# Second layer's attention: 64-row score tiles, probabilities turned by VectorE in 32x32 blocks, products in 32-row tiles

## The chip, the cores and the metric

One core of a Trainium2 chip runs the program. The metric is the device time of one execution in microseconds (us), the median over several runs.

## What is computed

Two transformer layers over x of shape (4, 1024, 128). Layer 0 is a causal attention of 16 heads of 8 with a relative bias, then a mixture of experts; layer 1 is the attention below, then two layers of local attention and MLP. Each part stands between a modulated layer norm and a gated sum with x. The change is in this part alone:

```python
q = (x @ Wq).reshape(b, s, 16, 64); k = ...; v = ...      # b = 4, s = 1024, x is 128 wide
scores = (1 / 8) * einsum('bqhd,bkhd->bhqk', q, k)
scores = scores + (-50.0) * triu(ones((s, s)), k=1)       # all keys count, later ones with 50 less
attn = softmax(scores)
out = einsum('bhqk,bkhd->bqhd', attn, v).reshape(b, s, 1024)
return out @ Wr
```

Since the mask only takes 50 off, no block of keys is left out: each query has 1024 keys.

## The kernel before, in words

The program is a row of stages, each a block in which every engine runs its own list, tied by semaphores. `attention(nc, g, 1)` (L885) is the stage in question. Everything is float32; scores are made from values split into a high part in the matmul's reduced float32 (F32R) and the rest.

The work is 64 *jobs*: 4 batches, 8 pairs of heads, and each pair's eight query tiles of 128 in two sets of four (`Plan.TILES_OF`). A job is eight steps, one for each tile and head. `turn` writes a job out for each engine; `turns` (L867) runs the first four jobs written out, 56 in a loop, then the rest. In a step:

- PE makes the scores of one tile and head against 1024 keys (L1136). The contraction is 128 rows: `q_stack` holds the high part of a head in one half of the rows and the low part in the other, `q_turned` the same with the halves exchanged, so that two matmuls of 512 columns a half make all four partial products: four in a step. Two pairs of PSUM banks take them in turn.
- DVE takes the minimum over the keys before the tile's own block (L1210), then in one instruction adds the mask to the rest and carries on the minimum (L1225). Scores are negated, so this is the row's maximum.
- ACT takes the exponential of 1024 elements with the sum beside it (L1326) into `probs`.
- For the job before, PE turns one block of 128 keys for four tiles and two heads by eight transposes (L1147) into two banks; DVE copies one bank (L1233), ACT the other (L1315), and PE multiplies them by `v`, 512 columns, two heads on two column tiles (L1163), summing over the steps in one bank.

One bank, `shared`, serves items in turn (`Plan.items`): six projections of the next pair (L1090, L1094), the inverse sums as rows (L1108), and the output projection of a finished job (L1115), which DVE adds to x (L1260). DVE scales a job's product by the inverse sums (L1276) and subtracts the high parts (L1189), ACT writes high parts (L1294) and values (L1300), POOL exchanges the halves for `q_turned` (L1061). SP loads weights and `h_pair`, the normed input of a batch, once a pair (L1003 on).

Other lines that the rows name: L630, L557 and L574 are layer 0's attention, where matmuls lie on four tiles of the array; L1821 and L1850 are the local attention, with two row tiles and two column tiles; L2350 transposes in the last stage on two row tiles; L2008 is a reduce and L2161 a multiplication in SBUF.

## Time and profile before

| | us |
|---|---|
| median of 3 runs | 4235.03 |
| lowest and highest | 4226.23, 4239.98 |
| profiled execution, its own time | 4225.78 |
| its span | 4223.8 |
| PE matmul busy, of the span | 3724.4 (88%) |
| DVE, ACT, POOL busy | 2953.0 (70%), 2253.0 (53%), 909.7 (22%) |
| mean granted clock of PE | 0.941 |

The span is the time from the first to the last instruction of one profiled execution. Busy time of PE is that in which some matmul is in flight. A granted clock of 1.0 is 2.4 GHz, 0.5 is 1.2 GHz. One execution after the other lies within 0.3%.

### The profile page before, as it was taken

What the parts mean: (1) busy time and instruction counts of PE and PEld (TensorE: products, weight loads), DVE (VectorE), ACT (ScalarE), POOL (GpSimd) and SP (SyncE); (2) the same over time, 40 slices, a digit from 0 to 9 for tenths busy, and PEclk for the clock granted to TensorE, in tenths of its full rate; (3) what the DMA queues carried; (4) which work ended last, traced back from release to release, by engine and by line L of the source; (5) the groups of instructions that cost most, each with busy time, mean ns of one, the idle gap of its engine ahead of it and who ended that gap; (6) DMA issues with size and microseconds to landing.
All of it is one profiled execution on the core that took longest, in us unless ns stands there. A gap on an engine that the chain in (4) does not pass through costs nothing. (4 is left out here: it accounts for less than half of the span.)

```text
span 4223.8 us, 72356 instructions
## 1 busy us (share of the span) xinstructions
PE 3724.4 (88%) x22868; PEld 2437.8 (58%) x22868; DVE 2953.0 (70%) x7572; ACT 2253.0 (53%) x4575; POOL 909.7 (22%) x663
## 2 busy tenths in 40 slices
PE   6799999599969999999999999999858887588877
PEld 3455555388846666666666666666546663366652
DVE  4677776455657777777777777777668885588866
ACT  2355555333346666666666666666446663366643
POOL 0000000000010000000000000000058882388850
PEclk8799999699979999999999999999979999799988
DMA  3100000100000000000000000000000000000000
GB/s 132 51 22 19 22 24 9 36 0 0 0 23 8 16 15 15 15 15 15 7 15 15 15 15 15 15 7 15 1 23 1 1 0 5 23 2 1 0 6 20
DMA packets 44577, 67.57 MB, mean 16 GB/s; under 512 B 8323, under 2 KB 29963, under 8 KB 43724
## 3 DMA queue, kind: packets, MB, share of 16 engines
q1 hardware_dynamic: 44412, 65.54, 4.7%
q8 instruction: 83, 1.36, 0.1%
q14 instruction: 82, 0.67, 0.1%
HBM read 38.20 MB, written 10.53 MB: 12 GB/s over the span
## 5 line engine op out<-in xcount | busy, mean ns | idle before, releaser
L1326 ACT ACTIVATE a_probs<-ps,a_row_min 128x1024 f32<-128x1024 f32 x512 | 571.1, 1115 | 252.1 <-DVE a_row_min L1225 251.9
L1163 PE MATMUL ps<-a_turned,a_v 128*64 128x512 f32 x2048 | 552.1, 617 | 32.2 <-DVE a_out_T L1276 32.2
L1210 DVE TENSOR_REDUCE a_plain_min<-ps 128x1 f32<-128x896 f32 (+6 forms) x448 | 309.4, 691 | 345.8 <-PE ps L1136 330.3
L1315 ACT ACTIVATE a_turned<-ps 128x512 f32<-128x512 f32 x512 | 305.7, 597 | 447.8 <-PE ps L1147 447.0
L1147 PE MATMUL ps<-ident,a_probs 128*128 128x128 f32 x4096 | 530.4, 272 | 2.2 <-ACT a_probs L1326 1.1
L1147 PEld LDWEIGHTS ps<-ident,a_probs 128*128 128x128 f32 x4096 | 477.6, 141 | 76.3 <-DVE a_turned L1233 6.0
L1136 PE MATMUL ps<-a_k_stack,a_q_stack 128*128 128x512 f32 x1024 | 492.3, 481 | 3.5 <-ACT a_probs L1326 3.5
L731 ACT ACTIVATE a_probs_T<-ps 128x512 f32<-128x512 f32 x576 | 312.1, 595 | 251.3 <-PE ps L585 215.4
L1136 PE MATMUL ps<-a_k_stack,a_q_turned 128*128 128x512 f32 x1024 | 404.2, 395 | 0.0
L1225 DVE CUSTOM_DVE_ANT_0 ps<-ps,a_causal_rows,a_plain_min 128x128 f32<-128x128 f32 (+6 forms) x448 | 340.2, 759 | 86.2 <-DVE a_plain_min L1210 86.2
L1233 DVE COPY a_turned<-ps 128x512 f32<-128x512 f32 x512 | 351.5, 687 | 8.4 <-PE ps L1147 8.4
L673 DVE TENSOR_REDUCE a_maxima<-ps 128x1 f32<-128x512 f32 (+3 forms) x512 | 246.5, 503 | 124.2 <-PE ps L557 123.9
L1136 PEld LDWEIGHTS ps<-a_k_stack,a_q_stack 128*128 128x128 f32 x1024 | 194.1, 190 | 215.3 <-issue 187.1
L1061 POOL CAST a_q_turned<-a_q_stack 64x1024 fp32r<-64x1024 f32 x128 | 132.5, 1035 | 561.5 <-DVE a_q_stack L1189 550.8
L1929 ACT ACTIVATE t_probs<-ps,t_row_min 128x192 f32<-128x192 f32 x512 | 208.1, 419 | 72.5 <-DVE t_row_min L2020 68.7
L2020 DVE CUSTOM_DVE_ANT_0 ps<-ps,t_mask 128x192 f32<-128x192 f32 x512 | 167.4, 389 | 104.2 <-PE ps L1821 98.1
L1808 PE MATMUL ps<-t_w_part,t_h_part 128*128 128x512 f32 x612 | 170.3, 425 | 70.2 <-DVE t_h_part L1988 60.7
L1136 PEld LDWEIGHTS ps<-a_k_stack,a_q_turned 128*128 128x128 f32 x1024 | 194.6, 190 | 52.7 <-issue 30.1
L677 DVE CUSTOM_DVE_ANT_0 ps<-ps,near_by_query 128x256 f32<-128x256 f32 (+1 forms) x576 | 208.2, 396 | 20.4 <-PE ps L557 20.4
L557 PE MATMUL ps<-a_k_rows,a_q_rows 24*128 24x512 f32 (+3 forms) x768 | 188.6, 434 | 31.3 <-DVE a_maxima L673 15.5
L1765 POOL TENSOR_TENSOR t_probs<-t_probs,t_inv_sum 128x768 f32<-128x768 f32 x128 | 187.8, 1467 | 117.3 <-DVE t_inv_sum L2027 117.3
L1754 POOL TENSOR_TENSOR t_inv_norm<-t_squared_norm,t_minus_half 128x16 f32<-128x16 f32 x68 | 197.9, 2911 | 1.2 <-DVE t_squared_norm L2013 1.2
(234 smaller groups left out, 7034.1 us busy)
## 6 DMA issues: line engine op xcount, KB each, us to landing
a_h_pair<-hT SPq DMA_DIRECT2D x32, 512.0 KB, 3.1
qk_dram<-pj_part SPq DMA_DIRECT2D x16, 512.0 KB, 3.3
a_q_rows<-qk_dram SPq DMA_DIRECT2D x192, 32.0 KB
a_k_rows<-qk_dram SPq DMA_DIRECT2D x192, 32.0 KB
mirrored<-bias_dram SPq DMA_DIRECT2D x2, 2048.0 KB
a_w_qk<-in_w_qk SPq DMA_DIRECT2D x64, 64.0 KB, 2.5
e_w<-in_w SPq DMA_DIRECT2D x3, 1024.0 KB
x<-in_x_in SPq DMA_DIRECT2D x4, 512.0 KB, 5.8
```

The source lines that it names most:

```text
L673: last = dve.tensor_reduce(m[:, row, h:h + 1], bank[:, col:col + n], AX, ALU.max)
L677: last = dve.tensor_tensor_reduce(out=bank[:, col:col + n], in0=bank[:, col:col + n], in1=g.near_by_query[:, G % 4 * 4 + h, first:first + ...
L731: act.activation(probs_T[(q + s) % 2][:, h, :], key_bank(slot), ACT.Exp).then_inc(probs_done, 1)
L1136: mm = pe.matmul(scores_bank(s)[:, k0:k1], q[:, h, q0:q0 + P], k_stack[n][:, h, k0:k1], start=(m == 0), stop=(m == len(q_stack[n]) - 1))
L1147: mm = pe.transpose(turn_bank[h][:, i * P:(i + 1) * P], probs[(J - 1) % 2][:, h, i, s * P:(s + 1) * P], g.ident[:])
L1163: mm = pe.matmul(out_bank[row:row + rows, off:], v[job // 2 % 2][:, kt, h, :], turned[h][kt % BUFFERS][:, off:], start=(kt < plan.group), ...
L1210: dve.tensor_reduce(plain_min[:, slot:slot + 1], sc[:, 0:plain], AX, ALU.min)\
L1225: dve.tensor_tensor_reduce(out=sc[:, plain:width], in0=sc[:, plain:width], in1=add, scale=1.0, scalar=floor, op0=ALU.add, op1=ALU.min, acc ...
L1233: dve.tensor_copy(turned[0][s % BUFFERS][:, off:], turn_bank[0][:, off:]).then_inc(turned_out[0], 1)
L1315: act.activation(turned[1][s % BUFFERS][:, off:], turn_bank[1][:, off:], ACT.Copy)\
L1326: act.activation(probs[J % 2][:, h, i, 0:width], scores_bank(s)[:, 0:width], ACT.Exp, bias=row_min[:, slot:slot + 1], scale=-1.0, accum_ou ...
L1929: done = act.activation(probs[s][:, j, P - LWIN:], score_of(j), ACT.Exp, bias=row_min[:, s, j:j + 1], scale=-1.0, accum_out=row_sum[:, s, ...
```

## The change

`attention` and `Plan` go; `attention1` takes their place, written out for all jobs without a loop. The jobs are the same number, but a job is now four neighbouring query tiles (0 to 3, or 4 to 7) of both heads of a pair.

PE: a tile's scores of both heads are made together (`scores`). A head's 64 dimensions lie in its own half of the rows, high and low parts in tensors of their own (`q_parts`, `k_parts`), and three partial products are made (high by high, high by low, low by high). There is one set of four score banks, two a head. In the jobs of tiles 0 to 3 the 512 later keys get their 50 by one more matmul a head of a constant (`ones`, `fifty`). The probabilities are not turned by PE. DVE turns each 32 x 32 block in place (`turn`), so that partition 32a + j, column 32b + i holds the probability of query 32a + i and key 32b + j. The product for key block b and query block a is a matmul with 32 rows of values and 128 columns (32 queries of each of four tiles), each a in its own rows of the array and bank, each head in its own 64 columns. Its values must lie in all four groups of partitions, so SP copies `v_own` out to `v_all` by 16 DMAs a pair.

POOL takes over the subtraction of the high part (`low`, from a whole copy that ACT makes), the multiplication by the inverse sums, their widening, and the addition to x. ACT copies the product, the output and the inverse rows out of PSUM.

```diff
-                            for k0 in range(0, width, BANK):
-                                k1 = min(width, k0 + BANK)
-                                for m, q in enumerate(q_stack[n]):
-                                    mm = pe.matmul(scores_bank(s)[:, k0:k1], q[:, h, q0:q0 + P], k_stack[n][:, h, k0:k1],
-                                                   start=(m == 0), stop=(m == len(q_stack[n]) - 1))
-                            mm.then_inc(scores_done, 1)
...
-                                    mm = pe.transpose(turn_bank[h][:, i * P:(i + 1) * P],
-                                                      probs[(J - 1) % 2][:, h, i, s * P:(s + 1) * P], g.ident[:])
...
-                                    mm = pe.matmul(out_bank[row:row + rows, off:], v[job // 2 % 2][:, kt, h, :],
-                                                   turned[h][kt % BUFFERS][:, off:], start=(kt < plan.group),
-                                                   stop=(kt + plan.group >= plan.steps(job)), tile_position=(0, row))
...
+                def spread_values(p):
+                    n = p % 2
+                    sp.wait_ge(v_done, 2 * (p + 1))
+                    if p >= 2:
+                        sp.wait_ge(product_done, 2 * (p - 1))
+                    for a in range(4):
+                        for c in range(4):
+                            sp.dma_start(v_all[n][32 * a:32 * a + 32, :, c, :], v_own[32 * c:32 * c + 32, :, :]).then_inc(v_in[n], 16)
...
+                def low(p, half):
+                    parts = (q_parts, k_parts)[half][p % 2]
+                    for n in range(2):
+                        pool.wait_ge(whole_done, 4 * p + 2 * half + n + 1)
+                        keys = slice(n * BANK, (n + 1) * BANK)
+                        pool.tensor_tensor(parts[1][:, keys], whole[n][:], parts[0][:, keys].bitcast(F32), ALU.subtract)\
+                            .then_inc(lo_done, 1)
...
+            @block.tensor
...
+                def scores(J, w):
+                    n, k = J // 2 % 2, 4 * J + w
+                    if w == 0 and J % 2 == 0:
+                        pe.wait_ge(lo_done, 4 * (J // 2 + 1))
+                    if k:
+                        pe.wait_ge(probs_done, 2 * k)
+                    tile = tile_of(J, w)
+                    plain = plain_half(J)
+                    for c in (plain, 1 - plain):
+                        keys = slice(c * BANK, (c + 1) * BANK)
+                        after = J % 2 == 0 and c == 1
+                        for m, (of_q, of_k) in enumerate(((0, 0), (0, 1), (1, 0))):
+                            for h, own in enumerate(TOP_LOW):
+                                mm = pe.matmul(score_bank(h, c), q_parts[n][of_q][own, tile * P:(tile + 1) * P],
+                                               k_parts[n][of_k][own, keys], start=(m == 0), stop=(m == 2 and not after),
+                                               tile_position=(64 * h, 0))
+                        if after:
+                            for h, own in enumerate(TOP_LOW):
+                                mm = pe.matmul(score_bank(h, c), ones[own, :], fifty[own, :], start=False, stop=True,
+                                               tile_position=(64 * h, 0))
+                        mm.then_inc(scores_done, 1)
+
...
+                def product(J, blocks):
+                    n = J // 2 % 2
+                    for b in blocks:
+                        for h in range(2):
+                            for a in range(4):
+                                rows = slice(32 * a, 32 * a + 32)
+                                mm = pe.matmul(g.ps[64 * h:64 * h + 64, 4 + a, 0:P], v_all[n][rows, b // 4, b % 4, 64 * h:64 * h + 64],
+                                               probs[J % 2][rows, h, :, 32 * b:32 * b + 32], start=(b == 0), stop=(b == BLOCKS - 1),
+                                               tile_position=(32 * a, 64 * h))
+                    if b == BLOCKS - 1:
+                        mm.then_inc(product_done, 1)
...
+                for J in range(JOBS + 3):
+                    for w in range(4):
+                        if job(J):
+                            scores(J, w)
+                        made = preps(J)
+                        if w == 0:
+                            if job(J - 2):
+                                pe.wait_ge(out_taken, J - 1)
+                            if J == 0:
+                                pe.wait_ge(whole_done, 4)
+                                pe.wait_ge(v_done, 2)
+                            if made:
+                                project(*made, 0)
+                                project(*made, 1)
+                            if job(J - 3):
+                                output(J - 3)
+                            if job(J - 1):
+                                rows_of_inv(J - 1)
+                        if w == 1 and made:
+                            if job(J - 3):
+                                pe.wait_ge(y_out, J - 2)
+                            project(*made, 2)
+                        if w == 2 and job(J - 1):
+                            if made:
+                                pe.wait_ge(whole_done, 4 * made[0] + 2 * made[1] + 2)
+                                pe.wait_ge(v_done, 2 * made[0] + made[1] + 1)
+                            if job(J - 3):
+                                pe.wait_ge(y_out, J - 2)
+                            pe.wait_ge(r_out, J)
+                            pe.wait_ge(turned, 8 * J)
+                            pe.wait_ge(v_in[(J - 1) // 2 % 2], 256 * ((J - 1) // 4 + 1))
+                        if w >= 2 and job(J - 1):
+                            product(J - 1, range(16 * (w - 2), 16 * (w - 1)))
+
+            @block.vector
...
+            @block.vector
...
+                def minima(J, w, h):
+                    slot = 8 * (J % 2) + 2 * w + h
+                    k = 4 * J + w
+                    plain = plain_half(J)
+                    dve.wait_ge(scores_done, 2 * k + 1)
+                    dve.tensor_reduce(part_min[:, slot:slot + 1], score_bank(h, plain), AX, ALU.min).then_inc(part_done, 1)
+                    dve.wait_ge(scores_done, 2 * k + 2)
+                    dve.wait_ge(part_done, 2 * k + h + 1)
+                    settle(dve, held)
+                    sc = score_bank(h, 1 - plain)
+                    at = BANK - w * P
+                    dve.tensor_tensor_reduce(out=sc, in0=sc, in1=later[:, at:at + BANK], scale=1.0, scalar=part_min[:, slot:slot + 1],
+                                             op0=ALU.add, op1=ALU.min, accum_out=row_min[:, slot:slot + 1]).then_inc(min_done, 1)
+
+                def turn(J, w, h):
+                    dve.wait_ge(probs_done, 2 * (4 * J + w) + h + 1)
+                    own = probs[J % 2][:, h, w, :]
+                    dve.transpose(own, own).then_inc(turned, 1)
+
+                for J in range(JOBS + 1):
+                    for w in range(4):
+                        if w == 0 and job(J - 1):
+                            dve.wait_ge(probs_done, 8 * J)
+                            if J >= 2:
+                                dve.wait_ge(wide_done, J - 1)
+                            dve.reciprocal(inv_sum[:], row_sum[:, (J - 1) % 2]).then_inc(inv_done, 1)
+                        if job(J):
+                            for h in range(2):
+                                minima(J, w, h)
+                        last = (J, w - 1) if w else (J - 1, 3)
+                        if job(last[0]):
+                            for h in range(2):
+                                turn(*last, h)
+
...
+            @block.scalar
...
+                def exps(J, w, h):
+                    slot = 8 * (J % 2) + 2 * w + h
+                    if w == 0 and h == 0 and J >= 2:
+                        act.wait_ge(product_done, J - 1)
+                        act.wait_ge(inv_done, J - 1)
+                    act.wait_ge(min_done, 2 * (4 * J + w) + h + 1)
+                    act.activation(probs[J % 2][:, h, w, :], g.ps[:, 2 * h:2 * h + 2, :].rearrange("p c n -> p (c n)"), ACT.Exp,
+                                   bias=row_min[:, slot:slot + 1], scale=-1.0,
+                                   accum_out=row_sum[:, J % 2, 2 * w + h:2 * w + h + 1]).then_inc(probs_done, 1)
...
+                for J in range(JOBS + 3):
+                    made = preps(J)
+                    for w in range(4):
+                        if w == 0:
+                            if job(J - 2):
+                                take_out(J - 2)
+                            if made:
+                                high(*made, 0)
+                            if job(J - 3):
+                                take_output(J - 3)
+                        if w == 1 and made:
+                            full(*made, 0)
+                            full(*made, 1)
+                        if job(J):
+                            exps(J, w, 0)
+                            exps(J, w, 1)
+                        if w == 0:
+                            if made:
+                                high(*made, 1)
+                            if job(J - 1):
+                                take_inv(J - 1)
+                        if w == 1 and made:
+                            values(*made)
+
+
+def experts(nc, g):
+
+    EM = EXPERTS * 2
+    CHUNKS = TOKENS // BANK
+    stage_sems = []
```

How the order of the work moves, on the two engines that the prediction speaks of. First PE. In the job written out before the end of the old stage, two steps read (a_k_stack and a_q_stack are the stacked parts, a_turned the turned probabilities, a_h_pair the input of a projection):

```order
L1136 MATMUL ps<-a_k_stack,a_q_stack 128x512
L1136 MATMUL ps<-a_k_stack,a_q_turned 128x512
L1136 MATMUL ps<-a_k_stack,a_q_stack 128x512
L1136 MATMUL ps<-a_k_stack,a_q_turned 128x512
L1147 MATMUL ps<-ident,a_probs 128x128 x8
L1163 MATMUL ps<-a_turned,a_v 64x512 x2
L1108 MATMUL ps<-ident,a_inv_wide 128x128 x4
L1136 MATMUL ps<-a_k_stack,a_q_stack 128x512
L1136 MATMUL ps<-a_k_stack,a_q_turned 128x512
L1136 MATMUL ps<-a_k_stack,a_q_stack 128x512
L1136 MATMUL ps<-a_k_stack,a_q_turned 128x512
```

In the new stage, one whole job of tiles 4 to 7 reads:

```order
L941 MATMUL ps<-a_k_part,a_q_part 128x512 x12
L957 MATMUL ps<-hT,a_w_qk 128x512 x2
L977 MATMUL ps<-a_w_out,a_out_T 128x128 x4
L968 MATMUL ps<-ident,a_inv_wide 128x128 x4
L941 MATMUL ps<-a_k_part,a_q_part 128x512 x12
L962 MATMUL ps<-a_w_v,hT 128x128 x4
L941 MATMUL ps<-a_k_part,a_q_part 128x512 x12
L987 MATMUL ps<-a_probs,a_v_all 64x128 x128
L941 MATMUL ps<-a_k_part,a_q_part 128x512 x12
L987 MATMUL ps<-a_probs,a_v_all 64x128 x128
```

The eight transposes of every step and the pair of 512-column products have become 128 matmuls of 128 columns behind the third and the fourth tile's scores (their operands stand as one row); the projections and the output stand behind the first tile's.

On DVE, two steps before (ISA is the masked minimum and the read of its result):

```order
L1210 TENSOR_REDUCE a_plain_min<-ps 128x1
L1225 ISA ps,a_row_min<-ps,a_causal_rows,a_plain_min 128x512
L1225 ISA a_row_min 128x1
L1233 COPY a_turned<-ps 128x512
L1210 TENSOR_REDUCE a_plain_min<-ps 128x1
L1225 ISA ps,a_row_min<-ps,a_causal_rows,a_plain_min 128x512
L1225 ISA a_row_min 128x1
L1233 COPY a_turned<-ps 128x512
```

And one tile after:

```order
L1043 TENSOR_REDUCE a_part_min<-ps 128x1
L1049 ISA ps,a_row_min<-ps,a_later,a_part_min 128x512
L1049 ISA a_row_min 128x1
L1043 TENSOR_REDUCE a_part_min<-ps 128x1
L1049 ISA ps,a_row_min<-ps,a_later,a_part_min 128x512
L1049 ISA a_row_min 128x1
L1055 STREAM_TRANSPOSE a_probs<-a_probs 128x1024 x2
L1043 TENSOR_REDUCE a_part_min<-ps 128x1
```

The copy of a turned bank has gone from behind each minimum; two transposes of the tile before stand behind the minima of a tile's two heads.

## Rows read from the trace of the kernel before

**Rows 1.** Stretch, length, busy us of PE, PEld, DVE, ACT, POOL (records), clock, DMA.
```profile
1208.00:3017.00 1809.00, 1769.39 (x9574) 1099.40 (x9573) 1313.27 (x2470) 1118.54 (x1899) 159.14 (x186) 1.00 0.04 14
1177.00:1208.00 31.00, 12.21 (x26) 5.56 (x25) 5.51 (x8) 6.11 (x10) 7.12 (x8) 0.50 0.08 26
3017.00:3041.00 24.00, 21.96 (x134) 12.14 (x132) 10.03 (x18) 7.53 (x14) 0.00 (x0) 1.00 0.00 0
```

**Rows 2.** Groups by line and shape, 1500 to 3000 us: busy, mean ns, idle before.
```profile
L1233 DVE COPY a_turned<-ps 128x512 f32<-128x512 f32 x422 | 289.7, 687 | 0.0
L1315 ACT ACTIVATE a_turned<-ps 128x512 f32<-128x512 f32 x422 | 252.0, 597 | 364.6 <-PE ps L1147 364.0
```

**Rows 3.** Timeline, 2002 to 2014 us: start, duration, engine, operation, idle before.
```profile
2005.24 1.16 PE L1115 MATMUL ps<-a_w_out,a_out_T 128*128 128x128 f32 x8
...
2009.55 0.48 PE L1136 MATMUL ps<-a_k_stack,a_q_stack 128*128 128x512 f32 x1
...
2010.33 0.39 PE L1136 MATMUL ps<-a_k_stack,a_q_turned 128*128 128x512 f32 x1
...
2010.56 1.03 PE L1147 MATMUL ps<-ident,a_probs 128*128 128x128 f32 x8
2010.76 0.69 DVE L1210 TENSOR_REDUCE a_plain_min<-ps 128x1 f32<-128x512 f32 x1 [1.16 <-PE ps L1136]
...
2011.53 1.08 PE L1163 MATMUL ps<-a_turned,a_v 128*64 128x512 f32 x4
...
2011.64 0.76 DVE L1225 CUSTOM_DVE_ANT_0 ps<-ps,a_causal_rows,a_plain_min 128x512 f32<-128x512 f32 x1 [0.19 <-DVE a_plain_min L1210]
2012.32 0.14 DVE L1225 DVE_READ_ACCUMULATOR2_ANT a_row_min<- 128x1 f32 x1
...
2012.50 1.11 ACT L1326 ACTIVATE a_probs<-ps,a_row_min 128x1024 f32<-128x1024 f32 x1 [0.27 <-DVE a_row_min L1225]
...
2012.54 1.12 PE L1090 MATMUL ps<-a_h_pair,a_w_q 128*128 128x512 f32 x2
...
2013.51 0.19 ACT L1326 ACTIVATION_READ_ACCUMULATOR a_probs<-ps,a_row_min 128x1 f32 x1
```

**Rows 4.** Matmuls on parts of the array: timelines, and L630's group, 183.5 to 183.9 us.
```profile
3300.03 0.21 ACT L1929 ACTIVATION_READ_ACCUMULATOR t_probs<-ps,t_row_min 128x1 f32 x1
...
3300.30 0.92 PE L1821 MATMUL ps<-t_k_ring,t_q_T 64*128 64x192 f32 x8 [0.46 <-ACT t_probs L1929]
...
3302.81 1.09 PE L1850 MATMUL ps<-t_probs_T,t_v_ring 128*64 128x128 f32 x16
...
4208.65 2.40 PE L2350 MATMUL ps<-ident,zA 64*128 64x64 f32 x40 [2.58 <-PEq L102]
...
L630 PE MATMUL ps<-a_probs_T,v_ones 128*9 128x128 f32 x8 | 0.4, 273 | 0.0
```

**Rows 5.** DVE: timeline, then a group, 1500 to 3000 us; POOL: a group of the whole span.
```profile
3305.54 1.21 DVE L2008 TENSOR_REDUCE t_squared_norm<-t_squares 128x16 f32<-128x1024 f32 x1
...
L1225 DVE CUSTOM_DVE_ANT_0 ps<-ps,a_causal_rows 128x1024 f32<-128x1024 f32 x54 | 66.6, 1233 | 35.0 <-PE ps L1136 25.0 <-DVE a_q_stack L1189 10.0
...
L2161 POOL TENSOR_TENSOR m_normed<-m_centred,m_rstd 128x512 f32<-128x512 f32 x18 | 22.7, 1263 | 224.8 <-DVE m_rstd L2285 188.0 <-PE ps L2185 36.8
```

**Rows 6.** The page's DMA issues: KB each, us to landing; then the timeline of SP.
```profile
a_h_pair<-hT SPq DMA_DIRECT2D x32, 512.0 KB, 3.1
...
1999.73 0.50 SPq L1003 DMA_DIRECT2D a_h_pair<-hT  x1
```

**Rows 7.** MLP and local attention: stretch, length, PE busy (records), granted clock, DMA.
```profile
3559.10:3562.50 3.40, 1.23 (x4) 1.00 0.00 0
3562.50:3565.90 3.40, 3.40 (x5) 0.55 0.00 0
...
3126.00:3511.00 385.00, 323.12 (x2802) 1.00 0.00 1
```

More of the change, by code:

```diff
@@ L24 @@
 HEADS = 16
-PAIRS = BATCH * HEADS // 2
 BIG = 1e30
@@ L847, in at @@
-def at(it, jj, f):
-    if isinstance(it, int):
-        return f(4 * it + jj)
-    per = f(4 * 3 + jj) - f(4 * 2 + jj)
-    return it * per + (f(4 * 2 + jj) - 2 * per)
-def wait(eng, sem, it, jj, f):
-    v = at(it, jj, f)
-    if not isinstance(v, int) or v > 0:
-        eng.wait_ge(sem, v)
 def settle(eng, sem):
     eng.sem_inc(sem, 1)
-def turns(eng, plan, turn):
-    last = plan.JOBS // 4 - 1
-    for jj in range(4):
-        turn(0, jj, jj)
-    with eng.Fori(1, last) as it:
-        for jj in range(4):
-            turn(it, jj, 8 + jj)
-    for jj in range(6):
-        turn(last, jj, 4 * last + jj)
@@ L880, in batch_of, with attention1 @@
[L880 to L891 removed]
+def attention1(nc, g):
+    JOBS = BATCH * HEADS
+    PAIR_COUNT = JOBS // 2
+    BLOCKS = SEQ // 32
     stage_sems = []
@@ L1073, in _ @@
-                for n in range(2):
-                    pair(0, n)
-                with pool.Fori(1, PAIRS // 2) as it:
-                    for n in range(2):
-                        pair(it, n)
+                pool.memset(later[:], 50.0).then_inc(ready, 1)
+                pool.wait_ge(ready, 1)
+                pool.affine_select(out=later[:], in_=later[:], compare_op=ALU.is_gt, fill=0.0, base=-BANK, pattern=[[1, SEQ]],
+                                   channel_multiplier=-1).then_inc(ready, 1)
@@ new lines, in high, with full @@
+                def high(p, half, n):
+                    act.wait_ge(prep_mm, 6 * p + 3 * half + n + 1)
+                    parts = (q_parts, k_parts)[half][p % 2]
+                    act.activation(parts[0][:, n * BANK:(n + 1) * BANK], item_bank(n), ACT.Copy).then_inc(hi_done, 1)
+                def full(p, half, n):
+                    before = 4 * p + 2 * half
+                    if before:
+                        act.wait_ge(lo_done, before - 1 + n)
+                    act.activation(whole[n][:], item_bank(n), ACT.Copy).then_inc(whole_done, 1)
```

581 lines of the change are left out of this document (160 added, 421 removed).

## The prediction

> **What bounds the kernel now.** I read the stages first. The second layer's attention is one stage, 1177 to 3041 us of the 4223.8 us span [rows 1]. In its steady part PE is busy 1769 of 1809 us at full clock, DVE 73% and ACT 62% [rows 1]. The groups agree: ACT stood idle 365 us of 1500 before its copies, all of it waiting for PE's transposes [rows 2]. So this stage is PE's, at (3017 - 1208) / 64 = 28.3 us a job, one job being four query tiles of 128 for two heads.
>
> Eight steps make a job. A step on PE is four score matmuls of 512 columns, started from 2009.55 to 2010.33, 0.23 us before the first of eight transposes, which hold PE 0.97 until the product, which holds it 1.0 [rows 3]: 1.0 + 1.0 + 1.0 = 3.0 us, 24 us in eight. Projections, output and inverse rows make up the other 4.
>
> **The change, part by part: what PE does.** *Scores.* Two heads lie in the two 64-row halves of PE, so six matmuls a head and tile (three partial products by two halves of the keys) run as six rounds of two, if the halves overlap. They do for L1821: eight records of 192 columns, two passes each, would need 8 x 0.16 = 1.28 us one after another, and take 0.92 with 0.28 of it the last one's way through [rows 4]. Six rounds by [rows 3]: 0.78 for four, two more at 0.23, and 0.39 to the last one's end, 1.63 us; the first half of the keys after 0.95. In every second job two more matmuls add the 50 of the mask, one round: 0.23 more.
>
> *Product.* 256 matmuls of 128 columns a job, on eight tiles of 32 x 64. L1850 has the same columns and weights on two tiles: 16 records in 1.09, the last one taking 0.28, so 0.81 / 7.5 = 0.109 us a round [rows 4]. Half a job's product (128 matmuls, 256 records, 32 rounds of eight) then takes 3.5 us. That asks for a matmul record every 14 ns. The nearest row for that many starts is L630: eight records of 128 columns on four tiles in 0.4 us, the last taking 0.273, so at most 18 ns apart, and these are two rounds of 0.109 at least, so the tiles and not the supply may set them [rows 4]. I take 14, and keep 18 for the range.
>
> The 64 transposes a job on PE (8 x 1.0 us) are gone, and with them the copies of the turned blocks by DVE (8 x 0.69) and ACT (8 x 0.60) [rows 2]. PE's sum a job: scores 4 x 1.5, product 7.0, projections, output and inverse rows some 4.3: 17 to 18 us. PE stops being the bound.
>
> **What binds instead.** One set of score banks serves: a tile's scores may start only when both heads' exponentials of the tile before have ended. So each tile is one chain. From the start of its scores:
> - 1.00: DVE starts the reduce of head 0's first half (0.95, and 0.04 from PE's end to DVE's start [rows 3]).
> - DVE then goes reduce 0.69, its own wait 0.19, masked minimum 0.68 until the next can start, and the same for head 1: 1.55 each [rows 3]. Head 1's minimum has landed at 1.00 + 1.55 + 1.55 + 0.14 = 4.25.
> - 4.29: ACT's second exponential, 1.20 with its read of the sum [rows 3], then 0.06 to PE [rows 4]: 5.55.
>
> So **5.55 us a tile**, 5.78 with the mask's round. Into the same time DVE must fit two block transposes of 128 x 1024, an operation that the trace has nowhere. Bounds: the SBUF reduce of 1024 elements, 1.21 [rows 5], from below, and twice that, 2.4, if it fills and empties its blocks in turn. I take 1.21: the masked minimum goes from 0.76 for 512 elements [rows 3] to 1.23 for 1024 [rows 5], under a nanosecond an element. DVE's own cycle is then 3.11 + 2.42 = 5.53: it just fits, and I take 5.6 and 5.8, **5.7 a tile**.
>
> In the first tile of a job ACT's order costs more: before the two exponentials stands the copy of an earlier job's output, which waits for PE's scores, two projections and the output matmuls. PE: 1.5 to where the score records are through, 2 x 0.86 for the projections (two records in 1.12, the last one's way of 0.28 taken off), output done 1.16 later [rows 3]: 4.4. Copy 0.60 [rows 2], two exponentials 1.10 + 1.20, 0.06: 7.4; with the mask's round 7.6. **7.5 us**.
>
> In the third and fourth tile PE runs scores and half a product, 1.5 + 0.2 + 3.5 = 5.2, under 5.7. The job: 7.5 + 3 x 5.7 = **24.6 us** against 28.3.
>
> **What is covered.** ACT's other copies (high parts, whole parts, values, inverse rows, outputs: eight a job at 0.60) lie in its idle time before head 0's exponential; without that cover they are the 1.8 us of the first tile over again. POOL takes over subtraction, multiplication by the inverse sums and the addition to x: four of 1.26 [rows 5] and a widening that I put at half of one, 5.7 us a job of 24.6; all are used a tile or more later. The values go by 16 DMAs of 128 KB per pair. SP issues one in about 0.5 us and the 512 KB of h_pair land 3.1 us after issue [rows 6], so 2 MB are there some 15 us after the copy, needed 30 us after. The loop is now written out, some 1,160 PE instructions a job; PE has 24 us to fetch them.
>
> **The clock.** PE now pauses 2.8 to 3.0 us in each of the first two tiles. In the MLP stage, pauses of this kind cost it the clock: 1.23 us of work in 3.4 us at 1.00, then the next stretch at 0.55 [rows 7]; the local attention, busy 323 of 385 us, stays at 1.00. At 1.2 GHz a tile's scores take some 1.4 us longer, all on the chain. 128 pauses; if a third of them does it, 43 x 1.4 = 60 us. Bounds: none, and every one, 180 us.
>
> **The sum.** Stage before: 31 us ahead of the first score, 1809 us, 24 us behind [rows 1]. After: 20 ahead (the same loads, but one pass of copies, with POOL's subtraction beside it), 64 x 24.6 less 10 us for the first jobs without output and the end of the last, 1564, then 20 behind, plus 60 for the clock: 1664 for 1864, 200 less. The profiled execution took 4225.8 us; 4026. The median of the three runs is 9 us (0.2%) over that profiled one. I say **4030 us**, with 3970 to 4110 for this case alone (no clock loss; 18 ns a record, 1.7 + 4.6 = 6.3 in two tiles, 77 us more).
>
> **Rivals.**
> 1. *PE can't start small matmuls that fast* (on the other side). If records start s ns apart, half a product is 256 s. It shows from s = 16 and eats the whole gain at 22: 200 / 128 = 1.6 us over 5.7, and (7.3 - 1.7) / 256 = 0.022 us. For it: no row has more than eight in a row; L2350's 40 records on two row tiles stand 54 ns apart, though its weight loads of 128 columns explain that [rows 4]. Against: L630's 18 ns. At 25 ns: 1.7 + 6.4 = 8.1 in two tiles, 2.4 x 2 x 64 = 307 more: **4340 us**. Chance 0.12. The Trainium skill has a rule for this (TensorE: Matmul & The Clock Gate, "Wait — 56ns, not 53.3ns?"): starts never come closer than about 25 ns however few columns. L630's row speaks against it when the matmuls lie on different tiles; by the rule the sum would be this rival's.
> 2. *The transposes take twice as long an element* (also slower). T = 2.4: DVE 3.11 + 4.8 = 7.9 in every tile, job 31.7, 3.4 over the 28.3: 64 x 3.4 - 20: **4420 us**. It decides from 3.11 + 2T = 7.07, T = 1.98. Against: no DVE row shown needs more than a nanosecond for one more element. Chance 0.05. The skill (VectorE: DVE Perf Modes, "The three transpose paths") gives 311 ns for 128 x 128, 2-byte; at 0.96 GHz this is one element a cycle and 178 ns beside it, an estimate of 1.25 us for 1024, the job 0.3 us longer. No row here shows a transpose on VectorE.
> 3. *The clock falls in nearly every pause and comes back late.* 2 x 1.4 more a job, and the product at half speed, 1.5 + 3.0 x 2 over its tile now and then: 24.6 + 2.8 + 2 = 29.4, with 40 us around and 10 off as in the sum: **4280 us**. Chance 0.08. For it: [rows 7]. Against: it comes back after one stretch there.
> 4. *No clock loss, and ACT's first tile free of its wait* (output matmuls ready earlier than I think): 4 x 5.7 and 0.7 of the 1.8 left, 23.5 a job, 64 x 23.5 + 30 = 1534: **3900 us**. Chance 0.1.
> 5. *The two heads' scores don't overlap on PE:* twelve rounds, 1.4 us a tile more, 64 x 4 x 1.4 = 358: **4390 us**. L1821 nearly excludes it. Chance 0.03.
>
> **How the numbers follow.** 0.62 for the forecast, 0.12, 0.05, 0.08, 0.1, 0.03 for the rivals. A difference under 0.3% can't be told from none. Rivals 1, 2, 3 and 5 hold 0.28. Slower has 0.21 of it: their milder forms (starts 20 to 22 ns apart, a clock's loss of 3 us a job) end level, 0.03, or a little faster, 0.04, which with 0.62 and 0.1 makes 0.76 for faster. Range: 3890, to take in rival 4, to 4290, to take in rival 3 (the clock); rivals 1, 2 and 5, 0.2 together, stay outside. The forecast's own 3970 to 4110 stands above.
>
> **What would show it.** Right: tiles 5.6 to 5.8 us apart and every fourth 7.5; L987 rounds of eight in 0.11 us; STREAM_TRANSPOSE at 1.2 to 1.25; DVE near 95% in the stage, PE near 70%; ACT waiting before the first exponential of a job for output records of PE; the granted clock between 0.9 and 1.0. Wrong: L987 half products over 5 us (rival 1), a transpose over 1.5 (rival 2), a clock under 0.85 (rival 3), or DVE waiting for POOL, which I left out.

## The result and the profile after

The changed kernel takes 4383.2 us (median of 4 runs, 4376.1 to 4393.2), the kernel before 4237.5 on the same chips (4 runs, 4226.2 to 4248.2): 1.035 times as long, 95% interval 1.031 to 1.038. Slower by 3.5%, where I had said 5% faster. The profiled execution took 4393.2 us, with a span of 4391.4.

First the stage by windows, as in [rows 1]: busy us and records of PE, PEld, DVE, ACT and POOL, the granted clock, DMA.

```profile
1222.00:3200.00 1978.00, 1454.56 (x37592) 1106.00 (x37588) 1309.99 (x2112) 867.97 (x1524) 378.78 (x375) 0.89 0.17 41
```

64 jobs in 1978 us are 30.9 a job, against 28.3 before and 24.6 forecast. No engine is full: PE 74%, DVE 66%, ACT 44%. The clock is 0.89 where it was 1.00. Then the groups of 1400 to 3100 us: busy, mean ns of one, idle time before them and what ended it.

```profile
L1055 DVE STREAM_TRANSPOSE a_probs<-a_probs 128x1024 f32<-128x1024 f32 x442 | 523.1, 1222 | 0.0
L987 PE MATMUL ps<-a_probs,a_v_all 32*64 32x128 f32 x28233 | 521.3, 292 | 163.0 <-issue 162.5
L987 PEld LDWEIGHTS ps<-a_probs,a_v_all 32*64 32x64 f32 x28233 | 460.9, 141 | 249.8 <-issue 249.6
...
L1113 ACT ACTIVATE a_y_own<-ps 128x512 f32<-128x512 f32 x55 | 32.8, 597 | 63.5 <-PE ps L977 63.5
```

The transpose costs what I put down, 1.22 us. The odd line is L987, the product: weight loads stood idle 250 us with no semaphore to wait for ("issue"). The last row is ACT's copy of an output, the one that the prediction put ahead of the first tile's exponentials: it waited 63.5 us for PE's output matmuls, 1.15 us a job. The timeline shows where, from the third tile of a job to the first of the next:

```profile
2007.13 2.93 PE L941 MATMUL ps<-a_k_part,a_q_part 64*128 64x512 f32 x12 [2.57 <-ACT a_probs L1080]
...
2009.98 2.54 PEld L987 LDWEIGHTS ps<-a_probs,a_v_all 32*64 32x64 f32 x161 [0.65 <-issue]
...
2013.68 0.19 ACT L1080 ACTIVATION_READ_ACCUMULATOR a_probs<-ps,a_row_min 128x1 f32 x1
2014.34 1.40 PEld L987 LDWEIGHTS ps<-a_probs,a_v_all 32*64 32x64 f32 x95 [1.82 <-issue]
...
2015.91 1.65 PE L941 MATMUL ps<-a_k_part,a_q_part 64*128 64x512 f32 x12
...
2017.49 0.41 PEld L987 LDWEIGHTS ps<-a_probs,a_v_all 32*64 32x64 f32 x21 [0.36 <-issue]
...
2018.64 1.84 PEld L987 LDWEIGHTS ps<-a_probs,a_v_all 32*64 32x64 f32 x128 [0.73 <-issue]
...
2021.19 0.19 ACT L1080 ACTIVATION_READ_ACCUMULATOR a_probs<-ps,a_row_min 128x1 f32 x1
...
2022.65 1.59 PEld L987 LDWEIGHTS ps<-a_probs,a_v_all 32*64 32x64 f32 x107 [2.18 <-issue]
...
2024.42 0.97 PE L941 MATMUL ps<-a_k_part,a_q_part 64*128 64x512 f32 x6
```

Four things are to be seen. First, the product runs fast when it runs: 161 records in 2.54 us, 128 in 1.84, 14 to 16 ns each. Second, it stops. From 2014.34 on, 95 + 12 + 21 weight loads and as many matmuls are 256 instructions; then comes a stop of 0.73; then 128 and 128, again 256, and a stop of 2.18. (I call 256 instructions that come between two such stops a *page*.) Third, the next tile's scores are late for it: ACT has ended its read of the sum at 2013.87 and at 2021.38, the scores start at 2015.91 and 2024.42, 2.0 and 3.0 us later, where 0.05 is usual. Fourth, the scores at 2007.13 took 2.93 us instead of 1.65: the granted clock in that stretch was 0.50, after a pause of 2.57 us.

The instruction queue in part 3 of the profile's page (packets, MB, share), before and after:

```profile
q8 instruction: 83, 1.36, 0.1%
```

```profile
q8 instruction: 363, 5.95, 0.6%
```

Between 1500 and 2700 us it moved nothing before, and 179 packets now: one in 6.7 us, 16 KB each.

Over jobs 5 to 60, by the starts of the first L941 record of each tile, the four tiles of a job take 7.96, 6.15, 8.42 and 8.28 us, together 30.8. The chain from those starts to the end of the second exponential accounts for 7.82, 6.01, 6.46 and 5.61. What is left is the time until the next scores start: 0.14 us after tiles 1 and 2, which is usual when counted from the exponential, but 1.96 and 2.68 us after tiles 3 and 4. Half a product spans 5.5 and 6.3 us, not 3.5. At full clock the scores take 1.65 us, and 1.88 with the mask's round; in 36, 52, 84 and 9% of the four tiles they take over a quarter longer, that is, they run wholly or in part at half clock.

Of the 167 us more, 28 arose ahead of the stage. The windows of the first layer's attention, whose code is unchanged, before and after:

```profile
400.00:700.00 300.00, 286.81 (x2304) 169.66 (x2300) 227.85 (x924) 174.22 (x324) 0.00 (x0) 0.95 0.07 20
```

```profile
400.00:700.00 300.00, 287.83 (x2169) 168.72 (x2169) 217.72 (x868) 166.85 (x310) 0.00 (x0) 0.87 0.07 20
```

The clock there is 0.87 for 0.95, and the experts' weights are asked for at 817.3 us instead of 789.5. In the profiles of the experiments, with the same code ahead, that point lies anywhere from 797 to 826, so a difference of this size arises from one execution to the next. But the kernel before has one profile, of one of its fastest executions (4226 us, where others of it on record took up to 4264), and none of the twelve with the new stage reaches its 789.5. Whether the change costs something ahead of its own stage is not shown. I compare stages: from the first load of a_w_qk to the end of the last product, 1860 us before, 1994 after.

### The profile page after: what moved, and what is told of

Its sections match the earlier page's. It is cut to its first block and busy times, and to the rows that moved or that the text cites. A ratio compares the mean times of both kernels' runs of the same rounds, so it can differ in the third digit from the quotient of the medians.

```text
span 4391.4 us, 122553 instructions
## 1 busy us (share of the span) xinstructions
PE 3420.1 (78%) x50772; PEld 2453.4 (56%) x50772; DVE 2933.7 (67%) x7188; ACT 1997.6 (45%) x4191; POOL 1135.8 (26%) x859
## 5 line engine op out<-in xcount | busy, mean ns | idle before, releaser
L941 PE MATMUL ps<-a_k_part,a_q_part 64*128 64x512 f32 x3072 | 554.4, 486 | 333.6 <-ACT a_probs L1080 322.5
L987 PE MATMUL ps<-a_probs,a_v_all 32*64 32x128 f32 x32768 | 601.6, 291 | 190.9 <-issue 189.6
L987 PEld LDWEIGHTS ps<-a_probs,a_v_all 32*64 32x64 f32 x32768 | 532.0, 140 | 291.0 <-issue 289.8
L1043 DVE TENSOR_REDUCE a_part_min<-ps 128x1 f32<-128x512 f32 x512 | 352.7, 689 | 510.7 <-PE ps L946 298.1
L1055 DVE STREAM_TRANSPOSE a_probs<-a_probs 128x1024 f32<-128x1024 f32 x512 | 605.8, 1222 | 0.0
L941 PEld LDWEIGHTS ps<-a_k_part,a_q_part 64*128 64x128 f32 x3072 | 327.8, 223 | 452.1 <-ACT a_probs L1080 354.2
L1049 DVE CUSTOM_DVE_ANT_0 ps<-ps,a_later,a_part_min 128x512 f32<-128x512 f32 x512 | 388.6, 759 | 159.1 <-PE ps L941 87.3
L584 PE MATMUL ps<-near_by_key,ident_r 128*128 128x256 f32 (+1 forms) x1152 | 200.5, 315 | 0.0
L1355 PE MATMUL ps<-e_h_part,e_w_part 128*128 x768 | 192.8, 400 | 1.6 <-DVEq L1385 1.6
L556 PEld LDWEIGHTS ps<-a_k_rows,a_q_rows 24*128 24x128 f32 x768 | 91.3, 198 | 179.7 <-DVE a_maxima L672 77.0
```

The source lines that it names most:

```text
L556: mm = pe.matmul(query_bank(slot)[:, col:col + nk * P], q_rows[G % 2][rows, tile * P:(tile + 1) * P], k_rows[G % 3][rows, k0 * P:(k0 + nk) ...
L584: mm = pe.matmul(key_bank(slot)[:, col:col + width], g.ident_r[:], g.near_by_key[part][:, q % 4 * 4 + h, first:first + width], start=False ...
L941: mm = pe.matmul(score_bank(h, c), q_parts[n][of_q][own, tile * P:(tile + 1) * P], k_parts[n][of_k][own, keys], start=(m == 0), stop=(m == ...
L987: mm = pe.matmul(g.ps[64 * h:64 * h + 64, 4 + a, 0:P], v_all[n][rows, b // 4, b % 4, 64 * h:64 * h + 64], probs[J % 2][rows, h, :, 32 * b: ...
L1043: dve.tensor_reduce(part_min[:, slot:slot + 1], score_bank(h, plain), AX, ALU.min).then_inc(part_done, 1)
L1049: dve.tensor_tensor_reduce(out=sc, in0=sc, in1=later[:, at:at + BANK], scale=1.0, scalar=part_min[:, slot:slot + 1], op0=ALU.add, op1=ALU. ...
```

## The experiments

All start from the changed kernel. The theories: **S**, the supply of PE's instructions holds up the product; **C**, the clock lost in PE's pauses stretches the chain; **D**, PE itself can't start small matmuls faster (rival 1). In the table, tile and job times are means over jobs 5 to 60 as above, the clock is that of 1500 to 2700 us, the stage is measured as above. All four are of one profiled execution. The time is a median of 4 runs, 8 for e6_fill; e1_no_product, e10_chain_fill, e4_wide and e5_loop_and_flat ran once. The kernel before, run beside each group of experiments, took 4242 to 4251 us (medians).

| kernel | tiles 1 to 4, us | job | clock | stage | time |
|---|---|---|---|---|---|
| changed kernel | 7.96 6.15 8.42 8.28 | 30.8 | 0.89 | 1994 | 4383 |
| e1_no_product | 9.66 5.69 6.82 6.86 | 29.0 | 0.74 | 1872 | 4274 |
| e10_chain_fill | 7.45 5.65 5.66 5.80 | 24.6 | 1.00 | 1600 | 3993 |
| e6_fill | 7.75 5.66 7.30 8.29 | 29.0 | 0.98 | 1884 | 4273 |
| e4_wide | 8.52 5.74 6.87 5.70 | 26.8 | 0.87 | 1741 | 4144 |
| e3_thirds | 7.54 7.49 6.13 6.12 | 27.3 | 0.95 | 1772 | 4172 |
| e7_thirds_fill | 7.64 6.62 6.09 6.12 | 26.5 | 0.98 | 1723 | 4114 |
| e12_order_only | 6.11 5.65 8.17 8.21 | 28.1 | 0.92 | 1837 | 4218 |
| e11_order_even | 5.84 6.60 6.18 6.17 | 24.8 | 0.99 | 1621 | 4012 |
| e8_thirds_order | 5.89 5.91 6.29 6.39 | 24.5 | 0.98 | 1605 | 4002 |
| e9_all | 6.54 5.85 6.35 6.29 | 25.0 | 0.99 | 1639 | 4027 |

### e5_loop_and_flat: the same instructions, resident and fetched

```diff
                 pe.wait_ge(ready, 4)
...
+                with pe.Fori(0, 8) as it:
+                    sixteen_rounds().then_inc(held, 1)
+                for n in range(8):
+                    sixteen_rounds().then_inc(held, 1)
```

`sixteen_rounds` is 16 times the product's eight matmuls, 32 x 64 weights and 128 columns, read from `ones`: 512 instructions.

> Added ahead of the stage's first projections, on PE alone: a body of 128 product matmuls (512 instructions, 32 x 64 weights, 128 columns, F32), run 8 times in a loop, then the same body written out 8 times. Same instructions and data. Theory S: the loop is resident and takes 8 x 3.5 to 4.0 = 28 to 32 us after its first turn; the written-out copy needs 16 pages at 4.2 us, some 67 us, with stops every 256 instructions. Theory D (PE's own rate): both take the same, 28 us or 48 us. The whole kernel is 95 us longer by S.

The whole took 4468 us, 85 more (expected 95). PE's timeline (start, length, records, idle time before), the loop's eight turns and the first page and more of the written-out copy in the first row:

```profile
1199.09 35.16 PE L999 MATMUL ps<-a_ones 32*64 32x128 f32 x2181 [5.54 <-POOL a_fifty L872]
1235.65 2.08 PE L999 MATMUL ps<-a_ones 32*64 32x128 f32 x128 [1.40 <-issue]
1239.11 2.08 PE L999 MATMUL ps<-a_ones 32*64 32x128 f32 x128 [1.38 <-issue]
...
1256.66 2.08 PE L999 MATMUL ps<-a_ones 32*64 32x128 f32 x128 [1.65 <-issue]
```

And the windows of either part:

```profile
1200.00:1231.00 31.00, 31.00 (x1959) 29.66 (x1951) 0.00 (x0) 0.00 (x0) 0.00 (x0) 0.94 0.00 1
1235.65:1285.10 49.45, 29.13 (x1792) 25.94 (x1792) 0.00 (x0) 0.00 (x0) 0.00 (x0) 1.00 0.02 5
```

In the loop PE never stops: once it has settled, from the fourth turn on, it takes 3.8 us a turn of 256 records, 15 ns each. Written out, the same matmuls come 128 at a time, 256 instructions with their weight loads, then 1.4 to 1.7 us of nothing, at full clock and with no semaphore in it: 14 pages in 49.45 us, 3.53 us a page for 1.85 of work. The instruction queue moved 16 packets of 16 KB between 1233 and 1287 us, and none from 1207 to 1232. By the records of this queue a packet starts 1.1 us after the first instruction of the page ahead of it, lasts 1.0, and its own page starts 1.4 later. So a page is asked for about when the one ahead of it begins, and costs 3.5 us or its own length, whichever is more. S is shown, with a page at 3.5 and not at 4.2; D is out, at 15 ns a record.

In the stage a page costs a little more, and the packets of the changed kernel show when. From 1300 to 2900 us, 161 of the instruction queue's packets follow the one before within 4.7 us. Where the other queues are nearly idle meanwhile the two are 3.7 us apart (94 pairs, median 3.69); where those queues are busy, over 30% of the 16 engines' time, with the values' copies above all, 4.1 us (56 pairs, median 4.19).

### e1_no_product and e10_chain_fill: the chain alone

e1_no_product:

```diff
-                            product(J - 1, range(16 * (w - 2), 16 * (w - 1)))
+                            product(J - 1, (0, 1) if w == 2 else (30, 31))
```

> Leaves out 28 of the 32 key blocks of every product: 32 matmuls a job stay of 256 (rows of the output that miss these blocks come out smaller). Theory S (supply): the product's 1,024 PE instructions a job arrive in pages of 256, one in about 4.2 us, so half products take 5.5 and 6.3 us instead of 3.5 and hold up the next scores by 1.9 and 2.6 us a job; without them the job is the chain alone, 8.0 + 6.2 + 6.0 + 5.7 = 25.9 us, 64 x 4.9 = 310 less than the changed kernel, about 4070 us, and no L987 gap. Theory C (clock): the pauses of PE cost more than I put down; then PE, with even less to do, is at half clock in nearly every tile: scores 2.9 us instead of 1.65 in all four, job over 28 us, about 4220 us. Both are in it if the time lies between.

4274 us, between the two. All lateness is gone (0.14 to 0.19 us after every tile), but the clock fell to 0.74 and the scores took 3.0 us in tiles 1, 3 and 4. Less work for PE made its remaining work slower. e10_chain_fill puts other work into the pauses:

```diff
+                def keep_busy(count):
+                    for _ in range(count):
+                        pe.matmul(item_bank(3), ones[:], fifty[:], start=True, stop=True)
...
+                                keep_busy(6)
                                 rows_of_inv(J - 1)
...
+                        if w == 1 and job(J - 1):
+                            pe.wait_ge(r_out, J)
+                            keep_busy(10)
...
-                            product(J - 1, range(16 * (w - 2), 16 * (w - 1)))
+                            keep_busy(12)
+                        if w == 3 and job(J - 1):
+                            product(J - 1, (0, 1, 30, 31))
```

> Leaves out 28 of 32 key blocks of the product as e1_no_product did, and fills PE's pauses with matmuls of 512 columns: 6, 10, 12 and 12 in the four tiles of a job. If the half clock was all that kept e1_no_product at 29.0 us a job, the scores take 1.65 to 1.9 us in every tile, tile 1 goes to 7.5 and the others to 5.6: 24.3 us a job, 64 x 4.7 = 300 under e1_no_product, 3970 us, at a granted clock of 0.97 or more. This is also the chain of the prediction by itself (24.6). If those tiles were long for another reason, the time stays near 4270.

3993 us, 281 less than e1_no_product by added work alone. The windows of e1_no_product, then of e10_chain_fill (length, then busy us and records of PE, PEld, DVE, ACT, POOL, the clock, DMA):

```profile
1500.00:2700.00 1200.00, 745.10 (x5822) 490.06 (x5815) 847.65 (x1368) 560.43 (x993) 246.98 (x246) 0.74 0.19 42
```

```profile
1500.00:2700.00 1200.00, 1077.98 (x8800) 773.27 (x8801) 999.95 (x1613) 666.50 (x1173) 298.03 (x294) 1.00 0.23 50
```

The clock goes from 0.74 to 1.00, and the column of DVE shows what that gives: DVE gets through 1613 records instead of 1368 in the same 1200 us. The chain without clock loss and without a late product takes 24.57 us a job.

### e6_fill: the clock alone

The changed kernel with `keep_busy(6)` ahead of the inverse rows and `keep_busy(8)` in tile 2, placed as above.

> The changed kernel with work added for PE's pauses: 6 matmuls of 512 columns into a free bank ahead of the inverse rows in tile 1 of each job, 8 in tile 2 (28 PE instructions more a job). Computes all. If the clock costs what the trace of the changed kernel shows (scores at 2.2 to 2.8 us instead of 1.65 in tiles 1 to 3), they fall to 1.7: 0.5 + 0.5 + 1.0 us less a job, 64 x 2.0 = 130 less, 4255 us, the granted clock at 0.97 or more. The product's late ends (1.9 and 2.6 us a job) stay. If the half clock only fell into slack, the time stays at 4380.

Expected 4255, measured 4273 (8 runs; 1.008 times the kernel before, 1.006 to 1.011). Its window:

```profile
1500.00:2700.00 1200.00, 976.32 (x24963) 745.96 (x24963) 847.67 (x1366) 564.83 (x993) 253.44 (x249) 0.98 0.18 43
```

The clock rose from 0.89 to 0.98, and the job fell by 1.81 us: the filling wins back 1.81 x 64 = 116 us. The scores of tile 3 went from 2.7 us to 1.8. The late starts stayed, 1.78 and 2.52 us. In tiles 1 and 4 a fifth to a quarter of the scores still run slow, 0.2 us a tile on the mean, so 116 is a little under the whole loss. C is shown, as the smaller part.

### e4_wide: half the instructions

The product reads the upper half of each value as bf16, in one pass, over 256 columns:

```diff
-                                mm = pe.matmul(g.ps[64 * h:64 * h + 64, 4 + a, 0:P], v_all[n][rows, b // 4, b % 4, 64 * h:64 * h + 64],
-                                               probs[J % 2][rows, h, :, 32 * b:32 * b + 32], start=(b == 0), stop=(b == BLOCKS - 1),
...
+                    own_p = own_p.unsqueeze(1).to_broadcast([32, 2, 4, 32])
+                    return pe.matmul(g.ps[64 * h:64 * h + 64, 4 + a, 0:2 * P], own_v, own_p, start=first, stop=last,
...
```

> Product matmuls read the upper 16 bits of each value as bf16, one pass instead of two, and the 128 columns twice over (256 columns), so PE streams as many columns with half the instructions: 512 a job in place of 1,024. The product comes out rounded. Theory S: a half product is one page and its own 3.5 us of columns, so no stall: job 25.9 to 26.5, about 4100 us. If what counts is the columns or the turn from tile to tile, the half product stays at 5.5 to 6.3 us and the time at 4380.

4144 us from one run; hardly a stop in the product (13 gaps over 0.3 us between 1500 and 2700 us), no lateness, and the clock at 0.87. It is weaker evidence than I meant: the starts of half a product mostly spanned 1.7 us and not 3.5, so a record of 256 bf16 columns takes PE no longer than one of 128 in F32 (13 ns apart), and PE's work was halved with the instructions.

### e3_thirds and e7_thirds_fill: the pages spread out

e3_thirds, with the copy of the values moved ahead of tile 2's exponentials:

```diff
-                        if w == 2 and job(J - 1):
+                        if w == 1 and job(J - 1):
...
-                        if w >= 2 and job(J - 1):
-                            product(J - 1, range(16 * (w - 2), 16 * (w - 1)))
+                        if w >= 1 and job(J - 1):
+                            cuts = (0, 10, 21, 32)
+                            product(J - 1, range(cuts[w - 1], cuts[w]))
```

> Spreads the product of a job over tiles 2, 3 and 4 (10, 11 and 11 key blocks) instead of 16 and 16 in tiles 3 and 4; the copy of the values goes ahead of tile 2's exponentials for it. Computes all. Theory S: 340 PE instructions a tile are 1.3 pages, 5.6 us at 4.2 a page, so the supply just keeps up with a chain of 5.7: the waits of 1.9 and 2.6 us shrink to 1 us or less a job, tiles 8.0 + 6.3 + 6.0 + 6.0, job about 26.5 us: 31 - 26.5 = 4.3 us x 64 = 280 less, 4110 us. Theory C: only one pause a job goes, and 0.4 us with it: 4350 us. Theory D (PE can't start them faster on average, whatever the pages): 256 records take 5.5 to 6.3, a third of the product then 3.9, with scores 5.6: same as S in time, but bursts show evenly wider steps and no stop every 256 instructions.

Expected 4110, measured 4172: 0.982 times the kernel before (0.977 to 0.988). Tiles 3 and 4 went from 8.4 and 8.3 us to 6.1 each; tile 2, 7.5 instead of 6.3, is where I missed: the scores there run slow, as above, in 48% of the jobs, and the next scores start 1.1 us after the exponential. e7_thirds_fill adds `keep_busy(6)` ahead of the inverse rows.

> The product in thirds, and 6 matmuls of 512 columns ahead of the inverse rows in tile 1, the one long pause left. Computes all. Theory C: scores of tile 2 go from 2.24 to 1.7 us, and the little that is left in the others goes too: 0.7 us a job, 45 us less than thirds alone, 4125 us. If the clock in that tile is covered by the wait for the values' copy, no change from 4172.

4114 us (0.967, 0.964 to 0.971): tile 2 went from 7.49 to 6.62, 0.8 of it in the chain, whose scores now take 1.78 us instead of 2.29.

### e12_order_only, e8_thirds_order, e11_order_even: the first tile

e12_order_only moves ACT's copy of an output:

```diff
                                 high(*made, 0)
-                            if job(J - 3):
-                                take_output(J - 3)
...
                                 high(*made, 1)
+                            if job(J - 3):
+                                take_output(J - 3)
```

> The changed kernel, product in halves, with only the output copy moved behind the exponentials of tile 1. Computes all. Tile 1 goes from 8.0 to 5.9 to 6.2 us; the halves still end 1.9 and 2.6 us late, and as PE's first pause is shorter and the page supply has less time to run ahead, tiles 3 and 4 may be 0.3 longer: job 30.8 - 1.7 = 29.1, 4275 us. If supply alone set the job whatever the chain (4.6 pages at 3.6 to 4.2 us are 16.6 to 19), nothing else would change; if tile 1's gain is given back by the product running late, 4380.

4218 us (0.992, 0.990 to 0.994), 57 better than expected. Tile 1 fell from 7.96 to 6.11, and nothing was given back: tile 2 became 0.5 us shorter too, its scores at full clock now (1.77 us for 2.27). The wait of 1.15 us and the copy of 0.60 make 1.75 of tile 1's 1.85. So the prediction's reason for a long first tile was right, and so was its price, 1.8. e8_thirds_order has both moves, with the product in 8, 12 and 12 blocks, e11_order_even in 10, 11 and 11.

> The product in 8, 12 and 12 key blocks over tiles 2 to 4, and ACT's copy of an output (y_own) behind the exponentials of tile 1 instead of ahead of them. Computes all. If tile 1 is long because that copy waits for the output matmuls, it goes from 7.5 to 5.9 us; the copies that pile up ahead of tile 2's exponentials cost up to 0.4 there, and 8 blocks instead of 10 give 0.5 back: job 27.3 - 1.6 = 25.7, 64 x 1.6 = 100 less than thirds alone, 4070 us. More pause on PE in tile 1 may cost clock: then up to 4120. If tile 1 is bound by something else (take_out, the high parts), no change from 4172.

> The later output copy with the product in 10, 11 and 11 key blocks: e8_thirds_order with only the split changed. Computes all. By supply, tile 2 with 64 matmul instructions a block pair more ends late again by some 0.5 us (as 0.98 in e7_thirds_fill against 0.33 in e8_thirds_order), tiles 3 and 4 by 0.2 less each: a wash, 4000 us within 0.5%. What it settles is that the 2.8 us a job between e3_thirds and e8_thirds_order are the copy's place and not the split.

e8_thirds_order takes 4002 us, **0.943 times the kernel before (0.941 to 0.944)**, the fastest that computes all; e11_order_even 4012 (0.943, 0.939 to 0.947). The split is a wash, as expected; against e3_thirds, with the same split, the place of the copy is worth 27.3 - 24.8 = 2.5 us a job, 1.7 in tile 1 and 0.9 in tile 2, where the clock now stays up (scores 1.77 us) with no fill. The groups of e8_thirds_order, 1400 to 2800 us:

```profile
L987 PEld LDWEIGHTS ps<-a_probs,a_v_all 32*64 32x64 f32 x29433 | 443.7, 132 | 224.4 <-issue 223.6
...
L1114 ACT ACTIVATE a_y_own<-ps 128x512 f32<-128x512 f32 x58 | 35.6, 613 | 1.2 <-PE ps L977 1.2
```

The copy waits for nothing now, 1.2 us in all. The product still stops for its pages, 224 us in all or 3.9 us a job; but most of it lies in PE's slack: the scores start only 1.3 us a job later than usual.

### e9_all: the fill on top

> Thirds (8, 12, 12), the later output copy, and the 6 matmuls in tile 1. Computes all. Gains add up if their causes are separate: 4172 - 100 - 45 = 4025 us, tiles near 5.8 to 6.0 each, job 24.8, 5% under the kernel before. If the fill delays the output matmuls' partner, the inverse rows, so far that ACT waits for them, tile 2 grows and the sum is lost again, 4070.

4027 us (0.946, 0.942 to 0.950). The number is as expected, but the gains did not add up: e8_thirds_order, without the fill, had 4002 already, 68 under its own expectation, so the fill gains nothing on top. The clock was up (0.98). In the profiled execution, 4044 us and the slowest of four, PE is late for the scores of tile 2, 0.76 us after the exponential instead of 0.14. The fill stands just ahead of them, so I put it down to that; the intervals of the two kernels overlap, and a loss is not shown.

## Why the prediction was wrong

- **What bound the kernel before** and what the chain is: right. The chain was put at 24.6 us a job; e10_chain_fill, which has it alone and at full clock, measured 24.57. The first tile, 7.5 forecast, was 7.45, and the others 5.65 to 5.80 for 5.7. The transpose was 1.22 for 1.21; the overlap of the two heads' scores held (12 records in 1.65 us). Only DVE's share, put near 95%, was 83% in e10_chain_fill: its waits inside a tile, which the prediction counted into DVE's cycle, are idle time. Rivals 2 and 5 are out.
- **The product: the step that failed.** The rate was right: 14 ns a record forecast, 14 to 16 measured in the unbroken stretches shown. The sentence "some 1,160 PE instructions a job; PE has 24 us to fetch them" compared totals over a job. The product asks for its 1,024 instructions in two bursts, at four pages in two tiles of 5.7 us; at 3.5 to 4.3 us a page as they come here, half a product took 5.5 and 6.3 us. From e6_fill to e10_chain_fill, both with the clock up, the job goes from 29.00 to 24.57: 4.43 us, **283 us** in all. Of these, 3.88 us a job (248 in all) are scores that start late behind the product. The other 35 us lie in the chains of tiles 1 and 4, where e6_fill still loses some clock, so they belong more to the next point.
- **The clock: mis-sized.** 60 us forecast, a third of 128 pauses. By e6_fill it is 116, and up to 150 with the 35 us just named. By the changed kernel's own trace it is 124: its scores take 1.94 us a job longer than those of e10_chain_fill. The price of one was right (1.4 us forecast; the scores wholly at half clock take 2.93 for 1.65, or with the mask's round 3.36 for 1.88), the count was not: 1.8 tiles a job run wholly or in part at half clock and not 0.67. The two pauses that I counted hit the scores behind them in 52 and 84% of the jobs, not in a third; tile 1, behind PE's stops and waits at a job's end, adds 36%. Rival 3, a clock below 0.85, did not come about; it was 0.89.
- **The sum.** The stage was put at 1664 us. Between the same bounds it took about 2003: the span of 4391.4 less 1205 ahead (1177 before and the 28 above) and the 1183 that followed it before. That is 339 more. The 283 and 116 - 60 = 56 for the clock make 339. The profiled execution took 367 us more than the 4026 forecast for it; the other 28 lie ahead of the stage, and their cause is open.
- **Rival 1** had the place and, at 4340 us, nearly the time, but not the mechanism. It supposed an even floor under the starts, 25 ns apart. The Trainium skill's rule of about 25 ns (TensorE: Matmul & The Clock Gate, "Wait — 56ns, not 53.3ns?") did not hold here for matmuls that lie on different tiles: 128 records in 1.84 us, in a resident loop as well as between two stops. Averaged over the pages e5_loop_and_flat has 49.45 us / 1792 = 27.6 ns, so a mean alone would have seemed to confirm it. So would the prediction's own sign for this rival, half products over 5 us, which the pages gave as well.
- The Trainium skill has the rule that bears on the failed step (Runtime: NRT & Kernel Launch, "Instruction fetch mechanics"): instructions arrive in 16 KiB blocks of 256, the next one fetched while the current one runs, so that crossing a boundary is mostly hidden. The runs agree on the block and on the one ahead; they disagree on hidden: where 256 instructions last 1.85 us, the stop is 1.6 and more (a page every 3.45 to 3.74 us).

## What to carry to other kernels

Count the instructions of a burst, not of a loop: a written-out stretch on PE passes 256 instructions (64 F32 matmuls with their weight loads, two passes each) in about 3.5 us here at best, though their work was 1.85. If the work of 256 is shorter, spread the burst until other work fills the rest, or keep it in a loop: e5_loop_and_flat shows that a loop of 512 instructions runs without the stops, but no run had the product itself in one. Taking work off an engine can cost it the clock for what stays: look at the granted clock of the stretch, and put useful work, or failing that idle work, into its pauses. And when a chain has become the bound, look for what stands ahead of its link only by the order of a list: moving one copy gave 2.5 to 2.7 us a job here, the fill 1.8 in the changed kernel, 0.8 on top of the thirds and nothing on top of both.

## What the runs showed of the hardware

- PE starts matmuls of 128 F32 columns on eight different 32 x 64 tiles 14 to 15 ns apart at full clock, weights loaded each time (e5_loop_and_flat: 128 in 1.84 us, 256 in 3.8).
- A page of 256 instructions costs 3.45 to 3.74 us where PE outruns it, with nothing else moving on the DMA engines (e5_loop_and_flat). In the stage of the changed kernel, beside the values' DMAs, pages began 4.3 and 4.0 us apart (2014.34, 2018.64, 2022.65); its instruction packets are 4.1 us apart on the mean where the other queues are busy and 3.7 where they are idle.
- A loop of 512 instructions on PE ran with no packet on the instruction queue (1207 to 1232 us of e5_loop_and_flat), and so did the loop of the kernel before (1500 to 2700 us).
- VectorE's block transpose of 128 x 1024 F32 takes 1.22 us (1.199 to 1.243), in place.
- Taking matmuls away lowered the granted clock of a stretch from 0.89 to 0.74; matmuls added in the pauses brought it to 1.00, and 1200 us then held 18% more of DVE's work (1613 records for 1368).
